# A recommendation tower on one core: two turns through DRAM replaced by 32x32 block transposes on VectorE, and statistics of the gathered rows by groups of features

**Profiler page.** How to read it: one execution, slowest core, us unless ns; L and a number is a source line. 1 busy time by engine, 2 the same in 40 slices (tenths; PEclk the granted TensorE clock), 3 DMA queues, 4 the chain that set the end, 5 groups by cost and what they waited for, 6 DMA issues and landing times.

```text
span 632.3 us, 17060 instructions
## 1 busy us (share of the span) xinstructions
PE 522.8 (83%) x6867; PEld 414.2 (66%) x6867; DVE 370.8 (59%) x845; ACT 283.9 (45%) x774; POOL 400.9 (63%) x425
## 2 busy tenths in 40 slices
PE   3767653849589989979899959997999699999877
PEld 3764542638377877767587738785778577867665
DVE  5533391745738676738486826684577647774510
ACT  0511141434536555535466525554455446555422
POOL 6777777777777777777777777777777774000000
PEclk9857775878879999979899969998999899999999
DMA  6716173483756778666758673869386936463310
GB/s 187 224 27 133 28 145 33 91 141 44 160 59 134 106 133 110 140 79 132 102 114 119 137 97 46 181 82 160 45 174 63 186 46 145 58 155 61 41 35 2
DMA packets 146955, 65.66 MB, mean 104 GB/s; under 512 B 131309, under 2 KB 132333, under 8 KB 146877
## 3 DMA queue, kind: packets, MB, share of 16 engines
q1 hardware_dynamic: 133566, 50.92, 40.9%
q0 software_dynamic: 13312, 13.66, 16.6%
HBM read 41.99 MB, written 22.55 MB: 102 GB/s over the span
## 4 chain that ended last, share of the span: by engine, by line
POOL 59%; issue 20%; PE 11%; DMA 7%; ACT 2%; DVE 1%; SPq 0%; ACTq 0%; DVEq 0%
POOL e_sb L406 59%; PE pW L627 3%; DMA z_dram<-zs 3%; DMA zb<-z_dram 2%; DMA e_sb<-tbl,idx_all 1%; PE pY L581 1%; PE pM L562 1%; PE pA L664 1%; PE pZ L497 1%; PE pA L522 1%; PE pA L700 1%; DMA idx_all<-ids 1%; PE pA L535 1%; PE pA L601 0%; PE pY L575 0%
## 5 line engine op out<-in xcount | busy, mean ns | idle before, releaser
L406 POOL DMA_INDIRECT e_sb<-tbl,idx_all x416 | 399.9, 961 | 129.1 <-issue 126.4
L1229 DVE TENSOR_REDUCE ssq<-sq 128x16 f32<-128x512 f32 x128 | 81.9, 681 | 52.9 <-ACT sq L926 51.0
L926 ACT ACTIVATE sq<-pY 128x512 f32<-128x512 f32 x128 | 69.5, 595 | 53.0 <-PE pY L581 53.0
L1242 DVE TENSOR_TENSOR T<-pY,rstd 128x512 f32<-128x512 f32 x128 | 88.5, 692 | 4.4
L522 PE MATMUL pA<-ident,e_sb 128*128 128x128 f32 x208 | 38.4, 335 | 56.6 <-DMA e_sb<-tbl,idx_all 56.6
L562 PE MATMUL pM<-mixw,en_sb 104*128 104x128 f32 x512 | 75.0, 293 | 2.7 <-DMA en_sb<-e_dram 2.7
L562 PEld LDWEIGHTS pM<-mixw,en_sb 104*128 104x128 f32 x512 | 68.5, 204 | 12.4 <-issue 7.5
L522 PEld LDWEIGHTS pA<-ident,e_sb 128*128 128x128 f32 x208 | 30.7, 174 | 64.3 <-DMA e_sb<-tbl,idx_all 60.9
L497 PE MATMUL pZ<-T 128*32 128x34 f32 x4096 | 60.2, 201 | 14.2 <-DVE T L1242 14.0
L581 PE MATMUL pY<-m_sb,lhs 64*128 64x256 f32 x512 | 70.7, 391 | 0.0
L497 PEld LDWEIGHTS pZ<-T 128*32 128x32 f32 x4096 | 45.7, 112 | 37.6 <-DVE T L1242 20.3
(11 more groups left out here) (162 smaller groups left out, 673.4 us busy)
## 6 DMA issues: line engine op xcount, KB each, us to landing
e_dram<-es_sb SPq DMA_DIRECT2D x32, 416.0 KB
en_sb<-e_dram SPq DMA_DIRECT2D x32, 416.0 KB
z_dram<-zs SPq DMA_DIRECT2D x32, 272.0 KB
zb<-z_dram SPq DMA_DIRECT2D x16, 544.0 KB
e_sb<-tbl,idx_all POOLq DMA_INDIRECT x416, 2.5
dt_all<-dT SPq DMA_DIRECT2D x2, 1024.0 KB, 5.3
wl<-WlT SPq DMA_DIRECT2D x1, 1024.0 KB
w<-W SPq DMA_DIRECT2D x2, 512.0 KB
```

What stands on the lines that cost most here:

```text
L406: pool.indirect_dma_start(out=e_sb[v][:, n * D:(n + 1) * D], out_offset=None, in_=tables[n], in_offset=bass.IndirectOffsetOnAxis(ap=idx_al ...
L926: nc.scalar.activation(sq[:, h, :], pY[:, h, :], ACT.Square).then_inc(sq_ready, 1)
L1229: V.tensor_reduce(ssq[:, h, :], sq[:, h, :].rearrange("e (b p) -> e b p", p=P), X, ALU.add)\
L1242: V.tensor_tensor(T[:, GC * c + h:GC * (c + 1):2, :, 0:P], pY[:, h, :].rearrange("e (k j p) -> e k j p", j=J, p=P), rstd2[:, h, :].rearran ...
```

**Starting point.**

| what | value |
|---|---|
| time, median of 3 runs | 634.46 us (629.04 to 634.97) |
| the profiled execution, its time and span | 633.99 us, span 632.3 us |
| TensorE busy (matmul) | 522.8 us, 83% |
| VectorE busy | 370.8 us, 59% |
| ScalarE busy | 283.9 us, 45% |
| GpSimd busy | 400.9 us, 63% |
| mean granted TensorE clock | 0.908 of full speed |
| DRAM traffic | 65.66 MB, 104 GB/s |

**Computes.**

```python
e = stack([tbl_n[ids[:, n]] for n in range(26)], axis=1)       # 2048 x 26 x 64, gathered
x = layer_norm(dense_t @ Wd.T, gd, bd)                         # 2048 x 128
y = layer_norm(einsum('bnd,ed->bne', e, Ws), gs, bs)           # each of 26 features to 128
y = layer_norm(einsum('bne,pn->bep', y, Wsi), gsi, bsi)        # 26 features mixed to 32
T = concatenate([x[:, None, :], swapaxes(y, 1, 2)], axis=1)    # 33 rows of 128
Z = einsum('bnd,bmd->bnm', T, T)                               # products of all pairs
out = layer_norm(Z[:, TRIL_I, TRIL_J] @ Wl.T, gl, bl)[:, :384] # 528 pairs to 512
h = concatenate([out, dense_t], axis=1)
h = relu(h @ W_top1 + b_top1); h = relu(h @ W_top2 + b_top2); y = h @ W_top3
```

**Patch.** The two round trips through DRAM are gone. In their place VectorE transposes 32x32 blocks in SBUF: es_sb, padded from 26 to 32 features, into en_sb (e_turn), and zs into zb (z_turn). The 26 features are padded to 32 on the mixing side too. The variance of the gathered rows is taken in three groups of features (16, 8 and 2), each with its own root, reciprocal and scaling, and the gathers of a later tile wait for the scaling of the group whose buffer they write. The projection has four PSUM banks instead of two; the row turns and Gram products share one bank (pA) instead of two, the pair products have one (pZ) instead of two, and T, zs and zb have half the buffers. The row turns and Gram products of tile t + 1 are done in the step of tile t, where the turns had been a step earlier; the top layers run for one tile at a time, with operands 128 wide instead of 256. The loop over the tiles is written with constant tile numbers, and the work after the last tile stands by itself.

```diff
 GC = G // CH
-JN = J * NS
+NP = 32
...
-        hT = sb("hT", [128, 3, 2, TB])
-        h1T = sb("h1T", [128, 4, 2 * TB])
-        h2T = sb("h2T", [128, 2, 2 * TB])
-        y_sb = sb("y_sb", [1, B])
+        hT = sb("hT", [128, 3, TB])
...
+        xr = m_sb[:, :, :].rearrange("b h (a e) -> b h a e", e=E)
+
...
-        pZ = ps("pZ", [128, 2, 512])
+        pY = ps("pY", [128, 4, 512])
+        pZ = ps("pZ", [128, 512])
         pW = ps("pW", [128, 512])

...
-                    sp.sem_inc(sp_step, 1)
-                    sp.dma_start(zb[v][:, :, :],
-                                 z_dram[bass.ds(t - 1, 1)].rearrange("o g j p q -> (o g j) p q"))\
-                      .then_inc(zb_loaded[v], 16)
-                if exists(t + 1):
-
...
-                        sp.wait_ge(scaled, 2 * (t + 1) + h + 1)
-                        sp.sem_inc(sp_step, 1)
-                        sp.dma_start(e_dram[bass.ds(t + 1, 1)].rearrange("o (b n) d -> (o b) n d", n=NS)[:, half, :],
-                                     es_sb[:, half, :]).then_inc(es_stored[v], 16)
-                    sp.wait_ge(es_stored[v], 32 * (i + u + 1))
-                    sp.sem_inc(sp_step, 1)
-
-                    if later(4 * t):
...
-                                     e_dram[bass.ds(t + 1, 1)].rearrange("o (g k) d -> (o k) g d", k=JN)[:, half, :])\
-                            .then_inc(en_loaded[v][h], 16)
-                if exists(t):
-                    z_store(t, u, 0)
-
-            tiles(sp, tile)
-            sp.wait_ge(y_ready, NT // 2)
...
             for t in range(NT):
-                i, v = t // 2, t % 2
-                if t >= 2:
-                    pool.wait_ge(scaled, 2 * (t - 1))
+                v = t % 2
                 for n in range(NS):
+                    if t >= 2 and n in (0, 16, 24):
+                        pool.wait_ge(scaled, 3 * (t - 2) + (0, 16, 24).index(n) + 1)
                     pool.indirect_dma_start(
                         out=e_sb[v][:, n * D:(n + 1) * D], out_offset=None, in_=tables[n],
                         in_offset=bass.IndirectOffsetOnAxis(ap=idx_all[:, t, n:n + 1], axis=0))\
-                        .then_inc(first_rows[v][n // 8] if i == 0 else gathered[v], 16)
+                        .then_inc(gathered[v][n // 8], 16)

...
+            def ln1_transpose(s, q):
+
+                v = s % 2
+                a, n = quarter(q)
+                pe.wait_ge(gathered[v][q], 16 * min(8, NS - 8 * q) * (s // 2 + 1))
+                if s == 0 and q == 0:
+                    pe.wait_ge(prep_dve, 4)
+                else:
+                    pe.wait_ge(ege_ready, 4 * s + q)
+                if s >= 2 and q == 0:
+                    pe.wait_ge(xt_rest, s - 1)
+                for k in range(n):
+                    last = nc.tensor.transpose(pA[:, 128 * k:128 * (k + 1)],
+                                               e_sb[v][:, 128 * (a + k):128 * (a + k + 1)], ident[:, :])
+                last.then_inc(tr_full, 1)
+
+            def ln1_gram(s, q):
+
+                a, n = quarter(q)
+                pe.wait_ge(et_ready, 4 * s + q + 1)
+                for k in range(n):
+                    last = mm(pA[:, 128 * k:128 * (k + 1)], eT[:, a + k, :], gram[:, :], start=True, stop=True)
+                last.then_inc(gram_full, 1)
...
+            def z_transpose(t):
+
+                pe.wait_ge(z_ready, t + 1)
...
+            def mlp_first(t):
+
+                pe.wait_ge(hT_ready, 3 * (t + 1))
...
+            for t in range(NT):
+                p, s = t - 1, t + 1
+
+                mix(t, 0)
+                project(t, 0)
+                mix(t, 1)
+                if t >= 2:
+                    mlp_second(t - 2)
+                if t >= 1:
+                    pairs(p)
+
+                project(t, 1)
+                mix(t, 2)
+                if t >= 2:
+                    mlp_third(t - 2)
+                z_fill(t, 0, 0)
+                z_fill(t, 0, 1)
+                if s < NT:
+                    ln1_transpose(s, 0)
+                if t >= 1:
+                    wl_product(p, WL_EARLY)
+                if s < NT:
+                    ln1_gram(s, 0)
+
+                project(t, 2)
+                mix(t, 3)
+                if s < NT:
+                    ln1_transpose(s, 1)
+                if t >= 1:
+                    wl_product(p, WL_LATE)
+                if s < NT:
+                    ln1_gram(s, 1)
+                z_fill(t, 1, 0)
+                z_fill(t, 1, 1)
+
+                project(t, 3)
+                z_fill(t, 2, 0)
+                z_fill(t, 2, 1)
+                if s < NT:
+                    ln1_transpose(s, 2)
+                if t >= 1:
+                    z_transpose(p)
+                if s < NT:
+                    ln1_gram(s, 2)
+                z_fill(t, 3, 0)
+                if s < NT:
+                    ln1_transpose(s, 3)
+                z_fill(t, 3, 1)
+                if s < NT:
...
+            def ln1_product(s, q):
+
+                v = s % 2
+                a, n = quarter(q)
+                dve.wait_ge(gathered[v][q], 16 * min(8, NS - 8 * q) * (s // 2 + 1))
+                dve.wait_ge(gram_full, 4 * s + q + 1)
+                V.tensor_tensor(ege[:, :, :].rearrange("b n d -> b (n d)")[:, 128 * a:128 * (a + n)],
+                                pA[:, 0:128 * n], e_sb[v][:, 128 * a:128 * (a + n)], ALU.mult)\
+                    .then_inc(ege_ready, 1)
+
+            def ln1_variance(s, g):
+
+                a, b = group(g)
+                dve.wait_ge(ege_ready, 4 * s + g + 2)
+                V.tensor_reduce(var1[:, a:b], ege[:, a:b, :], X, ALU.add).then_inc(sum1_ready, 1)
+                dve.wait_ge(sum1_ready, 3 * s + g + 1)
+                V.tensor_scalar(var1[:, a:b], var1[:, a:b], 0.0, None, ALU.max).then_inc(var1_ready, 1)
+
+            def ln1_scale(s, g):
+
+                a, b = group(g)
+                dve.wait_ge(sd1_ready, 3 * s + g + 1)
+                V.reciprocal(rstd1[:, a:b], sd1[:, a:b]).then_inc(rstd1_ready, 1)
+                dve.wait_ge(rstd1_ready, 3 * s + g + 1)
+                V.tensor_tensor(es_sb[:, a:b, :],
+                                e_sb[s % 2][:, :].rearrange("b (n d) -> b n d", d=D)[:, a:b, :],
+                                rstd1[:, a:b].unsqueeze(2).to_broadcast([TB, b - a, D]), ALU.mult)\
+                    .then_inc(scaled, 1)
+
+            def e_turn(s):
+
+                dve.wait_ge(scaled, 3 * s + 3)
+                if s >= 2:
+                    dve.wait_ge(mix_full, 4 * (s - 1))
+                V.transpose(en_sb[s % 2][:, :, :].rearrange("k g d -> k d g"),
+                            es_sb[:, :, :].rearrange("b n d -> b d n")).then_inc(en_ready, 1)
+
+            def z_turn(t):
+
+                dve.wait_ge(zs_ready, 4 * (t + 1))
+                if t >= 1:
+                    dve.wait_ge(cz_act, 2 * t)
+                V.transpose(zb[:, :, :], zs[:, :, :].rearrange("k g q -> k q g")).then_inc(zb_ready, 1)
+
...
+            def ln3_rows(t):
+
+                dve.wait_ge(sd3_ready, t + 1)
...
+            for t in range(NT):
+                p, s = t - 1, t + 1
+
+                if t >= 1:
+                    z_turn(p)
+                    compact(p)
+                sum_squares(t, 0, 0)
+                sum_squares(t, 0, 1)
+                normalize(t, 0, 0)
+                normalize(t, 0, 1)
+                if t == 0:
+                    split_wl((0, 1))
+
+                sum_squares(t, 1, 0)
+                sum_squares(t, 1, 1)
+                if t >= 1:
+                    pairs_rest(p)
+                normalize(t, 1, 0)
+                normalize(t, 1, 1)
+                if t == 0:
+                    split_wl((2, 3))
+
+                if s < NT:
+                    ln1_product(s, 0)
+                sum_squares(t, 2, 0)
+                sum_squares(t, 2, 1)
+                normalize(t, 2, 0)
+                normalize(t, 2, 1)
+                if t == 0:
+                    split_wl((4,))
+                if s < NT:
+                    ln1_product(s, 1)
+                    ln1_variance(s, 0)
+                if t >= 1:
+                    ln3_statistics(p)
+
+                sum_squares(t, 3, 0)
+                sum_squares(t, 3, 1)
+                if s < NT:
+                    ln1_scale(s, 0)
+                normalize(t, 3, 0)
+                normalize(t, 3, 1)
+                if t >= 1:
+                    ln3_rows(p)
+                if s < NT:
+                    ln1_product(s, 2)
+                    ln1_variance(s, 1)
+                    ln1_scale(s, 1)
+                    ln1_product(s, 3)
+                    ln1_variance(s, 2)
+                    ln1_scale(s, 2)
+                    e_turn(s)
+
+            z_turn(NT - 1)
+            compact(NT - 1)
+            pairs_rest(NT - 1)
+            ln3_statistics(NT - 1)
+            ln3_rows(NT - 1)


```

(281 more changed lines are left out.)

760 lines of the change are left out of this document (135 added, 625 removed).

**Forecast.** The prediction took TensorE's step of a tile, with its waits, as the bound: 77 us for the first step, 532 for 14 steps, 53 for the end, 662 us, taken as 652 us for overlap; range 595 to 705 us.

**Effect.** Change in run time: +17.3%.

| | before | after |
|---|---|---|
| time, median of 4 runs | 634.0 us (629.04 to 634.97) | 743.17 us (739.17 to 746.48) |
| ratio | | 1.173, 95% interval 1.166 to 1.181 |
| span of the profiled execution | 632.3 us | 744.8 us |
| TensorE busy | 522.8 us | 554.1 us |
| VectorE busy | 370.8 us | 492.9 us |

A forecast was written before the change was run, and what follows sets the result against it.

The forecast's parts named there:

- the round trips: The trips through DRAM in the old kernel; the last pair products were back at 607 us, 25 us before the end.
- the turn of z_sb: On TensorE in each tile's step, behind about 6.5 us of VectorE against 1.5 us of TensorE work: 5 us idle.
- one bank each: Single PSUM banks pM and pA in each tile's step, claimed to add about 3 us.
- The rival: Waits fit TensorE's spare 4.9 us a tile, gathers stay the pace, end at 590 us; faster by over 1%: 0.33.
- the row turn: VectorE's turn of the scaled rows, 2048 elements wide, in each tile's step: about 2.5 us.
- The step: One tile's pass through the loop: 29 + 8 = 37 us at full clock, 38 us at 0.85; 14 such passes, 532 us.
- the chain behind the Gram products: Product, variance, root, scaling and turn after the last Gram product: 5 us, just covered by the top layer.
- The lower clock: TensorE's clock of 0.85 instead of full: a tile's step taken as 38 us instead of 37.
- The first step: Start of the kernel through the first tile's step, claimed to end near 77 us.
- The close: What follows the 14 middle steps at the end of the kernel: 26 and 27 us, 53 us together.
- The overlap: Some waits would overlap across the whole kernel, so the sum of 662 us was taken as 652 us.
- an old spread over two steps: The earlier schedule hid waits that now stand in TensorE's list, as a row is used one step sooner; 8 us a tile.

**Why the prediction had the side right and the loss too small.**

**The main cause.** The change made the step of a tile 41.0 us long where TensorE had needed 29.0 us and the gathers 32.9. TensorE, which had 0.5 us of idle time in a fast step, now has 10.25, in waits for VectorE and ScalarE that stand in its own list, and 2.2 us more of busy time, about half of it from the lower clock (steps in which the longest wait was filled with matmuls and the clock held were 1.1 us shorter). The longest wait is 5.1 us a step for z_sb, the normalized product with Wl, whose rows VectorE makes behind the normalizations of the last chunk. They stood there before the change too; but then TensorE turned z_sb only in the next step, with Gram products and the mixing between (a fast step of before):

```profile
315.81 0.68 DVE L1222 TENSOR_SCALAR z_sb<-pW,mv,rstd 128x384 f32<-128x384 f32 x1
316.24 2.05 PE L535 MATMUL pA<-gram,eT 128*128 128x128 f32 x16
...
321.01 0.49 PE L641 MATMUL pW<-ident,z_sb 128*128 128x128 f32 x3
```

Now the turn stands in the same step, ahead of the Gram products, and TensorE waits. With only these rows moved forward in VectorE's list, and all work kept, the kernel took 711.3 us instead of 743.2. With that wait filled by matmuls that nobody reads and the row turn cut to an eighth it took 696.6 us.

**What was right.** That slower was likelier; that the round trips were worth little, because the gathers set the pace (in the kernel before TensorE waited 2.7 us in all for the scaled rows to come back). That the turn of z_sb would idle TensorE 5 us a step is right too (measured 5.1), with some luck: the prediction took 6.5 us of VectorE less 1.5 us of TensorE work beside it, and the trace has 5.2 us from the two sums to the end of the rows, and 0.2 to 0.8 us. Another 3 us were put down to one bank each for the mix (pM) and for the row turns (pA). The waits of a step of this kind are 3.2 us, but only 1.1 of them are at pA (0.8 until the turned rows are copied, 0.3 until a product is read); 0.7 is the first projection's wait for the copy of the mix just made, with pM one bank before as well, and 1.4 stands at the shared pair bank, which the prediction did not name. The rival, that the waits would fit into the 4.9 us a tile that TensorE had to spare, is out: they are 10.25 us.

**Terms that were too small.** What failed in the prediction is above all the length of a tile's step, and in it the row turn, whose wait was put at nothing. The sum was: first step done at 77 us, 14 steps of 38 us, then 53 us; 662 us, trimmed to 652 for overlap. The trace has 101.3 us, 14 steps of 41.5 us (counted from one first mix to the next), and 62 us; 744.8 us.

- The step (49 us). The row turn was priced at 2.5 us by the scaling of 832 elements in 1.03 us, and the chain behind the Gram products was called "just covered" by the top layer. The turn takes 4.24 us, and TensorE waits 1.8 us for it in each step. The lower clock was allowed 1 us; TensorE's busy time is 30.75 us where 29 were taken, of which the lower clock is some 1.1. The waits themselves make the clock fall, and that makes the price of a wait hard to add up.
- The first step (24 us). The prediction gave its 77 us without a working. In the trace the first mix starts at 63.3 us and the next tile's at 101.3, for the statistics of tile 1 stand between the chunks of tile 0 and run at tile 0's pace, at a granted clock of 0.75.
- The close (9 us). The last layers run with waits after each part, and partly at the lower clock: the first layer's 24 matmuls of the last tile take 4.98 us, 2.84 in a step at full clock.
- The overlap for which 10 us were taken off did not come.

**Where the mechanism was half right.** The prediction put the waits down to a row being used one step sooner, and to an old spread over two steps that had hidden them. For z_sb that holds, as the lines above show. For the gathered rows it can account for the 1.8 us wait at most. With their statistics and turn done two tiles ahead that wait went, and still the kernel took 744.3 us and its step stayed at 41.0, because TensorE's busy time rose by 1.8 us at a clock of 0.87 to 0.88 instead of 0.92. No run had the longer distance with the clock held, so what the distance is worth by itself stays open.

**The clock.** With the row turn cut down alone the kernel took 741.5 us, though TensorE's wait behind it was gone: after the 5.1 us wait for z_sb TensorE ran on at the lower of its two levels, 1.2 GHz, as far as the top layer, whose 16 matmuls took 3.58 us instead of 1.95. With matmuls in the wait, the same cut brought the step from 39.8 us, where the clock held, to 37.9 us. The Trainium skill, page "TensorE: Matmul & The Clock Gate", section "HAM oscillation — how this bites in real kernels", has this pattern: a wait in each turn of a loop throttles TensorE, so that what follows starts at the lower clock. The traces agree: the Gram products behind the wait take 1.92 us, and 1.06 when the wait is filled.

**The rival.** The two turns are 103 us on VectorE, nearly the 109 us lost, which invites the reading that VectorE's new work is the loss. It is a part of it: with the pair turn almost gone the kernel took 742.3 us, and with the rows of z_sb made earlier and both turns almost gone still 698.8, 12.5 us under the run with these rows earlier and the turns whole. Only the row turn was seen to cost time, 1.9 us a step where the clock held. Nor is it the work of the top layers at 128 columns: the matmuls of the first two are busy 117 us, against 115 us before.

**What stays open.** With the rows of z_sb made earlier, what was left of the wait filled and both turns cut down, the kernel took 692.5 us, at 37.6 to 38.1 us a step. So some 5 of the 8.7 us lost in a step are not isolated. In that run the matmuls put into the wait take 1.9 us of a step, so this much of the wait for z_sb is still there, and TensorE waits 5.5 us a tile in five other places: for the copies and products of the row bank, the pair bank, the copy of the mix, and T. In the fast steps of before the trace shows no such wait over 0.3 us. That points to the single banks and to lists that hand over after each part, but no run gave the banks back or moved the turn of z_sb back in TensorE's list, so it is argued and not shown.

**What to carry to other kernels.**

When transfers are taken out, look first at what paces the kernel: here the gathers did, and the old schedule kept TensorE busy 28.5 of 29.0 us in the steps where their rows were there. A new schedule has to be read for the time between two handovers on the busiest engine, not for the busy sums: 1.8 us less of VectorE work gave nothing, while the same work in another order gave 32 us. And a single change that gains nothing can be a half of one that does, when an idle TensorE returns at the lower clock: 1.7 and 6 us alone, hardly more than the spread of the runs, and 47 us together.

**What the runs showed of the hardware that was not expected.**

A turn by 32x32 blocks of f32 on VectorE takes about 2 ns an element of a partition: 2048 in 4.24 us, 1088 in 2.20 us. The row turn cut to 256 elements took 0.70 us, so each further element costs it 1.97 ns, where the scaling of the rows takes 0.69 us for 512 elements and 1.23 us for 1024, 1.05 ns for each further one. Both turns read and write with strides, and no run had them dense, so the share of the layout is open. The Trainium skill, page "Vector Engine (DVE) Microarchitecture Reference", section "3.8 The reshape front-end and per-opcode configuration", says that the transposing front end sustains one element per cycle in each lane. No run shows VectorE's cycle; these turns take nearly twice the scaling's time for each further element.
